# A decoder layer on one core: residuals added by TensorE in the accumulator bank, score maxima moved into the query rows by DMA, six extra matmuls and a moved epsilon

## The chip, the cores and the metric

The kernel runs on one core of a Trainium2 chip. The metric is the device time of one execution in microseconds (us). Times of one instruction are given in nanoseconds (ns) where that reads better. Engines are named as the profile names them: PE (TensorE), PEld (its weight loads), DVE (VectorE), ACT (ScalarE), POOL (GpSimd), SP (SyncE, which issues the DMAs here).

## What is computed

One decoder layer on x of 4 x 512 x 128 in float32, with a context of 4 x 77 x 128:

```python
x = layernorm(x + mamba2(x))                 # projection, causal conv of 4 taps, SSD scan, gate, W_out
x = layernorm(x + cross_attention(x, ctx))   # 16 heads of 8, 77 keys
x = layernorm(x + moe(x))                    # 8 experts of 256, top 2 of a softmax router
def layernorm(x): return (x - mean(x)) / sqrt(var(x) + 1e-5)
```

## The kernel before

The four rows of the batch go through one after the other. Row `b` has its tokens in `NT = 4` tiles of 128. A pass of the loop (`front(b, m)`, with `m = b - 1`) works on two rows at once: the scan and the first half of the attention of row `b`, and the second half of the attention and the whole mixture of experts of row `m`. Row 0 is a prologue without an `m`, passes 1 to 3 are the loop, and an epilogue finishes row 3 alone. Each engine runs its own program in order and waits on semaphores (`reach(engine, name, b, k)` waits until the k-th event `name` of row `b`), so the order of the code in each `@block` is the order on that engine.

The order of the work in a loop pass, which matters here:

1. `second_half(m, b)`: PE projects x of row `b`, then scores heads 8 to 15 of row `m` (`scores`, L476 to L482) with `values` between them. ACT takes the exponentials (`probability`, L766). DVE normalises row `m - 1`'s output, runs the nine conv taps (L1060) and then `divide` (L1205: two reciprocals of 128x256, two products).
2. `attention_out(m)` (L426): the output projection into PSUM bank F[0], then DVE adds the residual (`add_attention`, L1215, result `res[1]`), takes `statistics(1, m)`, POOL computes the reciprocal deviation (`deviation`, L1359: epsilon added at L1362, power at L1364), and DVE scales the four tiles (`normalise`, L1051 to L1056, in place in SBUF). Between them DVE runs `silu_x(2)`, on which PE's `x_by_tokens(b, 1)` waits. POOL runs, right behind `deviation(1, m)`, the decay mask of head 1 (L1378), two products for `ecs` (L1384) and the key copies (L1328).
3. `columns(m)` (L417): PE transposes the normalised tiles. Then come the state updates (L552), `logits(m)` (L401), and the 16 expert units (`unit`, L371; `down`, L389). Each unit is six matmuls of 512 columns and eight of 128 (a float32 matmul shows as two records). The units lie between the steps of row `b`: the scan's products (L571, L577), `W_out` (L588, bank F[1]), the first norm (`res[0]`, L1153), queries, key maxima, and the scores of heads 0 to 7.
4. Scores: `mt` holds, per head, minus the maximum of its scores as two rows (high and low part), heads in rows 0 to 15 and 16 to 31. `scores` adds it with a second matmul (L481) that picks the head's rows with a one-hot `sel`. The query tile `qst[:, g, :]` holds four heads of 32 rows each, of which rows 24 to 31 are kept out by zeros on the key side (`KEEP`, L1003).

`keep_busy(bank, n)` (L325) issues n matmuls of 512 columns whose result nobody reads. The epilogue and the prologue use it in waits. SP issues, per pass, the load of x in token order (L287), a copy of 64 rows (`lower_c`, L295) and the store.

Of the kernel before, what the change touches and what calls it, by code (L numbers as in the profile page):

```python
# [30 lines left out]
P = 128  # L31
# [5 lines left out]
NH = 2  # L37
# [12 lines left out]
IDENT, TRI, LAST, ONES, MQ, MK, KEEP, IND, SELC, IOTA = 0, 128, 256, 384, 512, 513, 514, 515, 531, 539  # L50
NCST = 547
# [3 lines left out]
def constants():  # L55
# [16 lines left out]
    c[:, IOTA:IOTA + E] = np.arange(E)  # L72
    return c


def decoder_kernel(nc, x_feat, x_tok, ctx_feat, small, cst, bo_row, w_in, w_out, wq, wk, wv, wo,
                   router, w1, v1, w2, bv_row, out):
    with ExitStack() as ctx:
# [97 lines left out]
        def xtok(h, c):  # L176
# [16 lines left out]
        c_low, stored, last_sum = sem("c_low"), sem("stored"), sem("last_sum")  # L193

# [15 lines left out]
            res0=1, res1=1, stat0=4, stat1=4, stat2=4, mv0=4, mv1=4, mv2=4,  # L210
# [55 lines left out]
        def _(sp):  # L266
# [18 lines left out]
            def load_tokens(b):  # L285
                reach(sp, "res0", b - 1, 1)
                sp.dma_start(xt[:, :, :], x_tok[:, b, :, :]).then_inc(ld_tok, 16)  # L287
# [8 lines left out]

            def store(b):
# [4 lines left out]
            lower_c(0)  # L302
            with sp.Fori(1, NB) as b:
                load_tokens(b)
                lower_c(b)
                store(b - 1)
# [11 lines left out]
        def _(pe):  # L318
# [107 lines left out]
            def attention_out(b):  # L426

                for t in range(NT):
                    if t % 2 == 0:
                        if isinstance(b, int):  # L430
# [3 lines left out]
                                   start=True, stop=True)  # L434
# [41 lines left out]
            def scores(b, h):  # L476
# [3 lines left out]
                pe.matmul(F[i][0:S, :], kst[:, h, :], qst[:, h // J, :], start=True, stop=False)  # L480
                pe.matmul(F[i][0:S, :], sel[:, h:h + 1].to_broadcast([P, S]), mt[:, :],  # L481
                          start=False, stop=True).then_inc(done["ksc"], 1)  # L482
# [32 lines left out]
            def front(b, m):  # L515
# [29 lines left out]
                if m is not None:  # L545
                    columns(m)
# [26 lines left out]
                for h in range(NH):  # L573
# [5 lines left out]
                    mm.then_inc(done["ydot"], 1)  # L579
                units(m, AT_GATE)  # L580
# [5 lines left out]
                for t in range(NT):  # L586
                    for h in range(NH):
                        mm = pe.matmul(F[1][:, t * D:(t + 1) * D], y1[:, h, t * P:(t + 1) * P],  # L588
                                       wout[:, h, :], start=(h == 0), stop=(h == NH - 1))
# [308 lines left out]
        def _(dve):  # L898
# [94 lines left out]
            def keys(g):  # L993

                dve.wait_ge(su["key32"], g + 1)
                if g:
# [7 lines left out]
                                  con[:, KEEP:KEEP + 1], None, ALU.mult).then_inc(su["key_in"], 1)  # L1004
# [21 lines left out]

            def statistics(k, b):
                if k == 2:
                    reach(dve, "yadd", b, E)
                else:  # L1030
                    reach(dve, f"res{k}", b, 1)
                for t in range(NT):
                    dve.bn_stats(bst[:, k, t, :], res[k][:, t, :]).then_inc(done[f"stat{k}"], 1)  # L1033
                for t in range(NT):
                    reach(dve, f"stat{k}", b, t + 1, alone=True)
                    dve.bn_aggr(mv[:, k, t, :], bst[:, k, t, :]).then_inc(done[f"mv{k}"], 1)  # L1036
# [431 lines left out]
```

## Time and profile before

| | us |
|---|---|
| median of 3 runs | 422.75 (422.02 to 424.59) |
| the profiled execution | 419.02 |
| its span, first to last instruction | 417.2 |
| PE busy in the span | 361.6 (87%) |
| DVE busy | 287.4 (69%) |
| ACT busy | 199.1 (48%) |
| POOL busy | 103.5 (25%) |

The span is what the views of the trace cover. The 1.8 us outside it are start and end of the program. The shares are means over stages with different limits, so they don't say which engine sets the end at a given place.

### The profile page before, as it was taken

The numbers are of one execution on the slowest core, as the hardware profiler recorded it, in microseconds if no ns is written. First come the engines' busy times: TensorE is split into PE (matmuls) and PEld (weight loads), VectorE is DVE, ScalarE is ACT, GpSimd is POOL, SyncE is SP. The second block draws the span as 40 slices with busy tenths as digits, with TensorE's granted clock in tenths as the row PEclk, the third lists the DMA queues.
The fourth block names the chain that finished last, engine by engine and source line by source line (L and its number), as shares of the span: only waits on it lengthen the run. The fifth ranks groups of instructions, "written<-read, shape, count | busy, mean of one in ns | idle before, by whom it ended". The sixth has DMA issues, their size and how long they took to land.

```text
span 417.2 us, 6624 instructions
## 1 busy us (share of the span) xinstructions
PE 361.6 (87%) x2078; PEld 270.6 (65%) x2078; DVE 287.4 (69%) x682; ACT 199.1 (48%) x462; POOL 103.5 (25%) x124
## 2 busy tenths in 40 slices
PE   7797868976989999939989999949999998989991
PEld 5576644355877785428877785438877774667881
DVE  4877486678988832986879642986979642566563
ACT  5775315782145466762154557752254565024440
POOL 5130441035041123151041213160041213102222
PEclk9999699986999999995999999986999999999999
DMA  8800000000000000100000000100000000000000
GB/s 275 326 3 6 21 0 0 2 13 1 2 3 0 0 2 0 63 0 0 0 0 0 0 0 0 63 0 0 0 0 0 0 0 25 2 0 2 1 2 25
DMA packets 4025, 8.71 MB, mean 21 GB/s; under 512 B 731, under 2 KB 1704, under 8 KB 3624
## 3 DMA queue, kind: packets, MB, share of 16 engines
q1 hardware_dynamic: 4008, 8.49, 5.8%
q8 instruction: 9, 0.15, 0.2%
q14 instruction: 8, 0.07, 0.0%
HBM read 6.92 MB, written 1.05 MB: 19 GB/s over the span
## 4 chain that ended last, share of the span: by engine, by line
PE 41%; DVE 34%; issue 10%; ACT 7%; POOL 4%; DMA 1%; DVEq 1%; POOLq 0%; ACTq 0%; SPq 0%
PE moe_y L397 9%; DVE smax L1183 6%; PE moe L381 5%; PE moe L382 4%; PE moe L385 4%; DVE stage L1015 3%; DVE res L1055 3%; DVE acc L1060 3%; PE front L490 2%; PE front L480 2%; PE front L552 2%; POOL rstd L1364 2%; PE front L495 2%; PE front L481 2%; DVE rsum L1210 2%
## 5 line engine op out<-in xcount | busy, mean ns | idle before, releaser
L397 PEld LDWEIGHTS moe_y<-w2s,stage 128*128 128x128 f32 x512 | 65.4, 191 | 11.5 <-ACT stage L722 7.3
L1342 POOL TENSOR_TENSOR res<-stage,res 128x512 f32<-128x512 f32 x31 | 39.7, 1281 | 132.2 <-ACT stage L722 132.2
L1015 DVE SCALAR_TENSOR_TENSOR stage<-stage,moe 128x512 f32<-128x512 f32 x64 | 43.8, 685 | 40.9 <-ACT stage L728 40.7
L728 ACT ACTIVATE stage<-moe 128x512 f32<-128x512 f32 x64 | 38.6, 602 | 66.3 <-PE moe L385 64.5
L397 PE MATMUL moe_y<-w2s,stage 128*128 128x128 f32 x512 | 68.1, 277 | 1.6 <-ACT stage L722 1.5
L381 PE MATMUL moe<-x2H,w1H 128*128 128x512 f32 x128 | 55.7, 435 | 2.0 <-DVE stage L1015 1.8
L722 ACT ACTIVATE stage<-moe_y,lg 128x128 f32<-128x128 f32 x124 | 35.5, 369 | 41.1 <-PE moe_y L397 31.2
L382 PE MATMUL moe<-x2H,w1L 128*128 128x512 f32 x128 | 51.9, 405 | 0.0
L385 PE MATMUL moe<-x2L,w1H 128*128 128x512 f32 x128 | 51.6, 403 | 0.0
L1020 DVE TENSOR_TENSOR stage<-stage,moe 128x512 f32<-128x512 f32 x64 | 44.0, 687 | 9.2 <-DVE stage L1015 7.1
L766 ACT ACTIVATE pr<-front 77x512 f32<-77x512 f32 x64 | 34.6, 595 | 12.2 <-PE front L481 12.1
L480 PE MATMUL front<-qst,kst 128*77 128x512 f32 x64 | 27.5, 430 | 4.2 <-ACT pr L766 3.5
L381 PEld LDWEIGHTS moe<-x2H,w1H 128*128 128x128 f32 x128 | 25.0, 195 | 9.4 <-DVE stage L1015 4.5
L1362 POOL TENSOR_SCALAR rstd<-mv 128x4 f32<-128x4 f32 x12 | 3.6, 297 | 108.0 <-DVE mv L1036 105.0
L385 PEld LDWEIGHTS moe<-x2L,w1H 128*128 128x128 f32 x128 | 24.8, 194 | 6.5 <-DVE x2L L1224 0.4
L382 PEld LDWEIGHTS moe<-x2H,w1L 128*128 128x128 f32 x128 | 25.0, 196 | 3.7
L1060 DVE SCALAR_TENSOR_TENSOR acc<-raw,cwh,acc 128x512 f32<-128x512 f32 x36 | 24.9, 750 | 3.4 <-ACT acc L757 3.2
L1055 DVE TENSOR_SCALAR res<-res,mv,rstd 128x128 f32<-128x128 f32 x32 | 17.7, 616 | 11.9 <-POOL rstd L1364 11.9
L1183 DVE TENSOR_REDUCE smax<-front 128x4 f32<-128x308 f32 x64 | 25.8, 471 | 0.0
L481 PE MATMUL front<-mt,sel 128*77 128x512 f32 x64 | 25.2, 394 | 0.0
L623 PE MATMUL front<-kst,qst 128*128 128x308 f32 x64 | 19.3, 362 | 3.6 <-DVE qst L1174 3.6
L1033 DVE BATCH_NORM_STATS2 bst<-res 128x6 f32<-128x128 f32 x44 | 9.6, 282 | 17.8 <-POOL res L1342 17.6
(211 smaller groups left out, 633.3 us busy)
## 6 DMA issues: line engine op xcount, KB each, us to landing
stage<-w SPq DMA_DIRECT2D x1, 1024.0 KB, 5.8
stage<-v SPq DMA_DIRECT2D x1, 1024.0 KB, 7.8
w2s<-w SPq DMA_DIRECT2D x1, 1024.0 KB, 9.8
xt<-x_tok SPq DMA_DIRECT2D x4, 256.0 KB, 3.0
xf<-x_feat SPq DMA_DIRECT2D x1, 768.0 KB, 5.4
out<-res SPq DMA_DIRECT2D x3, 256.0 KB, 2.5
pr<-xs SPq DMA_DIRECT2D x4, 128.0 KB, 2.2
gz<-w_in SPq DMA_DIRECT2D x1, 321.0 KB, 3.1
```

The source lines that it names most:

```text
L381: pe.matmul(M[k % 3][:, :], w1H[:, which, w], x2H[:, :], start=True, stop=False)
L382: pe.matmul(M[k % 3][:, :], w1L[:, which, w], x2H[:, :], start=False, stop=False)
L385: pe.matmul(M[k % 3][:, :], w1H[:, which, w], x2L[:, :], start=False, stop=True).then_inc(done["ab"], 1)
L397: mm = pe.matmul(Y[:, t * D:(t + 1) * D], mt_h[:, u % 3, t * P:(t + 1) * P], w2s[:, u, :], start=(u % FC == 0 and t == 0), stop=(u % FC == ...
L480: pe.matmul(F[i][0:S, :], kst[:, h, :], qst[:, h // J, :], start=True, stop=False)
L722: i = act.mul(ye[:, e % 2, t * D:(t + 1) * D], Y[:, t * D:(t + 1) * D], lg[:, 5, t, e:e + 1])
L728: act.activation(mt_u[:, u % 2, :], M[2 * u % 3][:, :], ACT.Tanh).then_inc(done["tanh_m"], 1)
L1015: dve.scalar_tensor_tensor(mt_u[:, u % 2, :], mt_u[:, u % 2, :], 1.0, a[:, :], ALU.add, ALU.mult).then_inc(done["moe_u"], 1)
L1020: dve.tensor_tensor(mt_h[:, u % 3, :], mt_u[:, u % 2, :], k[:, :], ALU.mult).then_inc(done["moe_h"], 1)
L1060: dve.scalar_tensor_tensor(acc[:, i, :], raw[:, i, k:k + L], cwh[:, TAPS * i + k:TAPS * i + k + 1], acc[:, i, :], ALU.mult, ALU.add).then_ ...
L1183: dve.tensor_reduce(smax[:, t, J * g:J * g + J], F[g][:, 0:J * S].rearrange("p (j s) -> p j s", j=J), AX.X, ALU.max).then_inc(done["tmax"], 1)
L1342: pool.tensor_tensor(res[2][:, :, :], ye[:, e % 2, :].rearrange("p (t d) -> p t d", t=NT), res[1 if e == 0 else 2][:, :, :], ALU.add).then ...
```

## The change

- **Residuals in the bank.** Four identity matmuls put the residual (`xt` for the first norm, `x1bo` for the second) into the bank, and the projection accumulates onto it. DVE's two additions of 128x512 are gone, and `statistics` and `normalise` read the bank in PSUM (`summed`). The identity matmuls stand ahead of `units(m, AT_GATE)` for the first norm, and at the head of `attention_out` for the second. `res[1]` is now written by `normalise` only.
- **Maxima as query rows.** For the heads of groups 1 to 3 (heads 4 to 15) SP copies the rows of `mt` by DMA into rows 24 and 25 of each head's 32 query rows: two DMAs per group, six per row of the batch, each 4 partitions of 2 KB. The key side has -1 in these rows (`MAXROW`), and the query weights and bias are padded with zeros there. The second matmul L481 stays for heads 0 to 3 only. PE waits for `max_rows[g]` ahead of heads 4, 8 and 12.
- **Six unread matmuls** per loop pass, `keep_busy(Y, 6)` ahead of `columns(m)`.
- **Epsilon** is added by DVE behind the statistics (`with_eps`), not by POOL. The aggregation follows each pair of `bn_stats`.

```diff
             def load_tokens(b):
-                reach(sp, "res0", b - 1, 1)
+                reach(sp, "wout_d", b - 1, 1)
...
+            def maxima_to_rows(b):
+
+                reach(sp, "mt_r", b, 1)
+                for g in range(1, G):
+                    for k in range(2):
+                        sp.dma_start(qst[24 + k:P:32, g, :].bitcast(F32),
+                                     mt[HA * k + J * g:HA * k + J * g + J, :].bitcast(F32)).then_inc(max_rows[g], 16)
...
             with sp.Fori(1, NB) as b:
                 load_tokens(b)
                 lower_c(b)
+                maxima_to_rows(b)
                 store(b - 1)
...
             def attention_out(b):
 
+                reach(pe, "bo_r", b, 1)
+                for t in range(NT):
+                    pe.matmul(F[0][:, t * D:(t + 1) * D], ident, x1bo[:, t, :], start=(t == 0), stop=False)
...
                     mm = pe.matmul(F[0][:, t * D:(t + 1) * D], att[:, t * P:(t + 1) * P], wos[:, :],
-                                   start=True, stop=True)
+                                   start=False, stop=(t == NT - 1))
...
                 reach(pe, "prob", b, h - 1)
-                pe.matmul(F[i][0:S, :], kst[:, h, :], qst[:, h // J, :], start=True, stop=False)
-                pe.matmul(F[i][0:S, :], sel[:, h:h + 1].to_broadcast([P, S]), mt[:, :],
-                          start=False, stop=True).then_inc(done["ksc"], 1)
+                g, j = divmod(h, J)
+                if g and j == 0:
+                    pe.wait_ge(max_rows[g], 32 * (b + 1))
+                mm = pe.matmul(F[i][0:S, :], kst[:, h, :], qst[:, g, :], start=True, stop=(g > 0))
+                if g == 0:
+                    mm = pe.matmul(F[i][0:S, :], sel[:, h:h + 1].to_broadcast([P, S]), mt[:, :],
+                                   start=False, stop=True)
+                mm.then_inc(done["ksc"], 1)
...
                 if m is not None:
+                    keep_busy(Y, 6)
                     columns(m)
...
                     mm.then_inc(done["ydot"], 1)
+                pe.wait_ge(ld_tok, 16 * (b + 1))
+                for t in range(NT):
+                    pe.matmul(F[1][:, t * D:(t + 1) * D], ident, xt[:, t, :], start=(t == 0), stop=False)
                 units(m, AT_GATE)
...
+            def with_eps(k, b):
+                reach(dve, f"mv{k}", b, NT)
+                dve.tensor_scalar(rstd[:, k, 0, :], mv[:, k, :, 1], EPS, None, ALU.add).then_inc(done[f"eps{k}"], 1)
+
+            def summed(k, t):
+
+                return res[2][:, t, :] if k == 2 else F[1 - k][:, t * D:(t + 1) * D]
+
             def statistics(k, b):
                 if k == 2:
                     reach(dve, "yadd", b, E)
-                else:
-                    reach(dve, f"res{k}", b, 1)
-                for t in range(NT):
-                    dve.bn_stats(bst[:, k, t, :], res[k][:, t, :]).then_inc(done[f"stat{k}"], 1)
-                for t in range(NT):
-                    reach(dve, f"stat{k}", b, t + 1, alone=True)
-                    dve.bn_aggr(mv[:, k, t, :], bst[:, k, t, :]).then_inc(done[f"mv{k}"], 1)
+                for t in range(NT):
+                    dve.bn_stats(bst[:, k, t, :], summed(k, t)).then_inc(done[f"stat{k}"], 1)
+                    if t % 2:
+                        for i in (t - 1, t):
+                            reach(dve, f"stat{k}", b, i + 1, alone=True)
+                            dve.bn_aggr(mv[:, k, i, :], bst[:, k, i, :]).then_inc(done[f"mv{k}"], 1)
+                with_eps(k, b)
...
                 for t in range(NT):
-                    dve.tensor_scalar(out[:, t, :], res[k][:, t, :], mv[:, k, t, 0:1], rstd[:, k, 1, t:t + 1],
+                    dve.tensor_scalar(out[:, t, :], summed(k, t), mv[:, k, t, 0:1], rstd[:, k, 1, t:t + 1],
...
-                dve.wait_ge(ld_tok, 16 * (b + 1))
-                dve.tensor_tensor(res[0][:, :, :], F[1][:, :].rearrange("p (t d) -> p t d", t=NT),
-                                  xt[:, :, :], ALU.add).then_inc(done["res0"], 1)
                 statistics(0, b)
...
             def add_attention(b):
                 reach(dve, "wo_d", b, 1)
-                reach(dve, "bo_r", b, 1)
-                dve.tensor_tensor(res[1][:, :, :], F[0][:, :].rearrange("p (t d) -> p t d", t=NT),
-                                  x1bo[:, :, :], ALU.add).then_inc(done["res1"], 1)
                 statistics(1, b)
...
             def deviation(k, b):
 
-                reach(pool, f"mv{k}", b, NT, alone=True)
-                pool.tensor_scalar(rstd[:, k, 0, :], mv[:, k, :, 1], EPS, None, ALU.add).then_inc(done[f"eps{k}"], 1)
-                reach(pool, f"eps{k}", b, 1)
+                reach(pool, f"eps{k}", b, 1, alone=True)
                 pool.tensor_tensor(rstd[:, k, 1, :], rstd[:, k, 0, :], half[:, :], ALU.pow).then_inc(done[f"rstd{k}"], 1)
```

## Rows read from the trace of the kernel before

**Rows 1.** The page: the span, and the chain that ended last, by engine.

```profile
span 417.2 us, 6624 instructions
PE 41%; DVE 34%; issue 10%; ACT 7%; POOL 4%; DMA 1%; DVEq 1%; POOLq 0%; ACTq 0%; SPq 0%
```

**Rows 2.** Windows: stretch, length, busy (x instructions) by engine, granted clock, DMA.

```profile
92.00:94.00 2.00, 1.11 (x4) 0.71 (x4) 0.78 (x1) 1.23 (x6) 1.93 (x2) 0.50 0.00 0
...
100.00:102.00 2.00, 2.00 (x14) 1.67 (x12) 1.22 (x6) 0.59 (x1) 0.00 (x0) 0.69 0.00 0
...
184.00:186.00 2.00, 0.00 (x0) 0.00 (x0) 2.00 (x3) 0.25 (x1) 2.00 (x3) 1.00 0.00 0
...
196.00:198.00 2.00, 2.00 (x10) 1.62 (x9) 1.02 (x3) 0.60 (x1) 0.00 (x0) 0.80 0.00 0
```

**Rows 3.** Timeline of DVE in pass 2: start, length, instructions, idle before.

```profile
179.82 0.69 DVE L1218 TENSOR_TENSOR res<-front,res 128x512 f32<-128x512 f32 x1
180.54 0.87 DVE L1033 BATCH_NORM_STATS2 bst<-res 128x6 f32<-128x128 f32 x4
...
181.62 0.66 DVE L1072 SCALAR_TENSOR_TENSOR xs<-xs,acc 128x512 f32<-128x512 f32 x1
183.59 4.03 DVE L1055 TENSOR_SCALAR res<-res,mv,rstd 128x128 f32<-128x128 f32 x4 [1.32 <-POOL rstd L1364]
...
212.03 1.99 DVE L1055 TENSOR_SCALAR x<-res,mv,rstd 128x128 f32<-128x128 f32 x4
```

**Rows 4.** Timeline of POOL beside it, in pass 2.

```profile
181.87 0.50 POOL L1362 TENSOR_SCALAR rstd<-mv 128x4 f32<-128x4 f32 x1 [4.79 <-DVE mv L1036]
...
183.46 1.26 POOL L1378 TENSOR_TENSOR dd<-dd,con 128x512 f32<-128x512 f32 x1
```

**Rows 5.** Line L1055 alone: duration min/median/max in ns, first and last start.

```profile
L1055 DVE TENSOR_SCALAR res<-res,mv,rstd x32: 339/348/1300, 93.2 to 414.5; 128x128 f32<-128x128 f32 x32
```

**Rows 6.** Timelines of DVE and of POOL in the prologue.

```profile
21.14 1.12 DVE L1098 TENSOR_SCALAR raw<-front,scb 128x128 f32<-128x128 f32 x4
...
21.78 1.27 POOL L1378 TENSOR_TENSOR dd<-dd,con 128x512 f32<-128x512 f32 x1 [1.94 <-ACT dd L789]
```

**Rows 7.** Timeline of PE in pass 2, from the transposes of the second norm.

```profile
187.68 1.12 PE L423 MATMUL front<-con,res 128*128 128x128 f32 x4 [4.62 <-DVE res L1055]
...
191.48 1.88 PE L404 MATMUL moe_y<-wr,rsum 128*128 128x8 f32 x8
193.21 0.77 PE L381 MATMUL moe<-x2H,w1H 128*128 128x512 f32 x1
...
197.73 1.95 PE L571 MATMUL front<-dd,raw 128*128 128x128 f32 x16
...
214.07 0.66 PE L599 MATMUL front<-con,x 128*128 128x128 f32 x4 [0.99 <-DVE x L1055]
```

**Rows 8.** Timeline of PE in pass 2, a piece of the scores with their units.

```profile
242.63 1.05 PE L397 MATMUL moe_y<-w2s,stage 128*128 128x128 f32 x8
243.44 0.47 PE L480 MATMUL front<-qst,kst 128*77 128x512 f32 x1
243.75 0.39 PE L481 MATMUL front<-mt,sel 128*77 128x512 f32 x1
243.98 0.39 PE L480 MATMUL front<-qst,kst 128*77 128x512 f32 x1
```

**Rows 9.** Timelines of ACT in pass 2 and in row 0, and of PE in row 0.

```profile
234.99 0.59 ACT L873 ACTIVATE mt<-front 32x512 fp32r<-32x512 f32 x1 [2.51 <-PE front L630]
...
61.67 0.59 ACT L873 ACTIVATE mt<-front 32x512 fp32r<-32x512 f32 x1 [8.79 <-PE front L630]
...
65.05 0.46 PE L480 MATMUL front<-qst,kst 128*77 128x512 f32 x1 [0.20 <-ACT pr L766]
```

**Rows 10.** DMA issues: size each, median us to landing.

```profile
pr<-xs SPq DMA_DIRECT2D x4, 128.0 KB, 2.2
```

**Rows 11.** Timeline of PE in the epilogue.

```profile
366.11 0.66 PE L423 MATMUL front<-con,res 128*128 128x128 f32 x4 [0.41 <-DVE res L1055]
```

More of the change, by code:

```diff
@@ L48 @@
 NSMALL = 29
-IDENT, TRI, LAST, ONES, MQ, MK, KEEP, IND, SELC, IOTA = 0, 128, 256, 384, 512, 513, 514, 515, 531, 539
-NCST = 547
+IDENT, TRI, LAST, ONES, MQ, MK, KEEP, IND, SELC, IOTA, MAXROW = 0, 128, 256, 384, 512, 513, 514, 515, 531, 539, 547
+NCST = 548
 WZ, WX, WDT = 0, 256, 640
@@ L72, in constants @@
     c[:, IOTA:IOTA + E] = np.arange(E)
+    c[:, MAXROW] = -1.0 * ((r == 24) | (r == 25))
     return c
@@ L193, in decoder_kernel @@
         c_low, stored, last_sum = sem("c_low"), sem("stored"), sem("last_sum")
+        max_rows = [sem(f"max_rows{g}") for g in range(G)]
         su = {n: sem(f"su_{n}") for n in (
@@ L209, in decoder_kernel @@
             conv=9, xs_r=3, gz_r=2, bw_r=6, m_r=2, s_r=6, y1_r=2,
-            res0=1, res1=1, stat0=4, stat1=4, stat2=4, mv0=4, mv1=4, mv2=4,
+            stat0=4, stat1=4, stat2=4, mv0=4, mv1=4, mv2=4,
             norm0=4, norm1=4, norm2=4, x1l=1, qh_r=2, qc_r=2, qst_r=4, tmax=16, msplit=3,
@@ L302, in _ @@
             lower_c(0)
+            maxima_to_rows(0)
             with sp.Fori(1, NB) as b:
@@ L588, in front @@
                         mm = pe.matmul(F[1][:, t * D:(t + 1) * D], y1[:, h, t * P:(t + 1) * P],
-                                       wout[:, h, :], start=(h == 0), stop=(h == NH - 1))
+                                       wout[:, h, :], start=False, stop=(t == NT - 1 and h == NH - 1))
                 mm.then_inc(done["wout_d"], 1)
@@ L1003, in keys @@
                 dve.tensor_scalar(kc[:, :, g, :], kst0.rearrange("p (b s) -> p b s", b=NB),
-                                  con[:, KEEP:KEEP + 1], None, ALU.mult).then_inc(su["key_in"], 1)
+                                  con[:, KEEP:KEEP + 1], con[:, MAXROW:MAXROW + 1],
+                                  ALU.mult, ALU.add).then_inc(su["key_in"], 1)
             def values_in():
@@ L1049, in last_expert @@
                     dve.bn_aggr(mv[:, 2, t, :], bst[:, 2, t, :]).then_inc(done["mv2"], 1)
+                with_eps(2, b)
             def normalise(k, b, out):
@@ L1425, with padded @@
     a = {k: np.asarray(v) for k, v in inputs.items()}
+    def padded(w):
+        w = w.copy()
+        w[..., np.arange(HA * 32) % 32 >= 24] = 0.0
+        return w
     heads = np.arange(HA).reshape(G, J)
@@ L1437 @@
         np.broadcast_to(a["L0_attn_D_skip"], (P, NH)),
-        a["L0_xattn_bq"][stacked].reshape(G, P).T,
+        padded(a["L0_xattn_bq"][stacked]).reshape(G, P).T,
         a["L0_xattn_bk"][stacked].reshape(G, P).T,
@@ L1450 @@
         "w_out": a["L0_attn_W_out"].T.reshape(NH, P, D).transpose(1, 0, 2),
-        "wq": a["L0_xattn_Wq"].T[:, stacked],
+        "wq": padded(a["L0_xattn_Wq"].T[:, stacked]),
         "wk": a["L0_xattn_Wk"].T[:, stacked],
```

## The prediction

> **What bounds the kernel now.** I read the page first. Its chain is 41% PE and 34% DVE [rows 1], so neither engine alone sets the end, and each edit has to be priced at its place. Then I read the timelines of the four engines over pass 2 (about 161 to 254 us), because three loop passes make most of the span. They show three kinds of stretch.
>
> - From 161 to 188 us DVE leads. Its conv taps, `divide`, the residual addition at 179.82, statistics, silu and the norm follow each other, and the reader is to see that the norm at 183.59 takes 4.03 us for four instructions [rows 3], though the same line takes 0.34 us at best and 1.30 at worst [rows 5]. POOL runs products of 1.26 us right beside it [rows 4], and each of the four takes about as long as one of those.
> - From 187.7 to 197.7 PE runs at half its clock. The windows give the granted clock as 1.00 while PE is idle from 184 to 186, and at 0.80 from 196 to 198, on its way back [rows 2]; a half is 1.2 GHz of 2.4. PE had idled 4.62 us ahead of the transposes at 187.68 [rows 7].
> - From 197.7 to the end of the pass PE has work nearly all the time: matmuls of 512 columns start 0.23 us apart (243.75, 243.98), and eight records of `down` take 0.81 us until the next start (242.63 to 243.44) [rows 8]. Here every matmul counts, with a wait of 0.99 us for the first norm at 214.07 [rows 7].
>
> **The change part by part.** I work out pass 2 as a timetable, and take pass 3 as the same.
>
> *Epsilon on DVE.* POOL's L1362 took 0.50 us at 181.87 [rows 4], since DVE's silu ran from 181.62 to 182.28 [rows 3]. Behind the change DVE needs one more instruction of 4 elements, some 0.2 us with its wait (an estimate between nothing and the 0.5 us of POOL's row), and POOL's power still starts only when silu is over. So this buys about 0.1 us for the third norm, where POOL has nothing else, and nothing for the second. The aggregations are only reordered: 0.
>
> *Addition of the second residual.* DVE's 0.69 us at 179.82 goes [rows 3]. PE pays with four identity matmuls, eight records, 0.81 us by `down` [rows 8]. They lie in PE's wait for `att_r`: the second product of `divide` comes about 1 us after PE has nothing else, so they cost nothing. Without this cover they would cost 0.8 us. With 0.2 us for epsilon against it, silu ends and the norm starts 0.55 us earlier. Reading PSUM: the nearest row is L1098, tensor_scalar of the same 128x128 from PSUM, four in 1.12 us [rows 6], and the same line from SBUF has a median of 0.348 us [rows 5]. I take no difference for the norm. `bn_stats` from PSUM has no row. From SBUF four take 0.87 us [rows 3]; I bound the four by 0.87 and 1.12 us and take 0.87. The upper bound costs 0.25 us for each of the eight norms that now read PSUM, 2.0 us in all. The Trainium skill ("VectorE: DVE Perf Modes", the section on the TRN2 errata) gives a fixed 58 cycles for SBUF sources and 120 for PSUM sources, at 0.96 GHz, so 65 ns more per instruction. By it the eight DVE instructions of a norm would pay 0.5 us, eight norms 4.2 us, and the time would be 405.2 in place of 401.0. The row of L1098 beside L1055 does not show this difference, so I stay with the rows.
>
> *The second norm without POOL in its way.* In the prologue L1098 runs from 21.14 to 22.26 while POOL's product L1378 starts at 21.78 and takes 1.27 us [rows 6], and its four instructions take 1.12 us, not longer. So an instruction with a PSUM source goes beside POOL where one from SBUF waits it out. 4.03 us become 1.12: 2.9 us less. The norm then ends near 184.2 instead of 187.6. What is late next is the queue of DVE behind it: gates, decay products and `x2L`, after which ACT copies and the logits start. That distance is kept: 187.62 to 191.48 [rows 3, 7], 3.86 us.
>
> *Six unread matmuls.* At 0.23 us they take 1.4 us, and they start when `x_by_tokens(1)` ends, near 182.6, so they end near 184.0 and hide in the wait for the norm. At half clock they would take 2.6 us. PE's wait of 4.62 us [rows 7] shrinks to some 0.2. I take it that the clock stays at 1.00. From the norm's end to L571 it is now 197.73 - 187.62 = 10.1 us. At full clock: 3.86 until the logits, 0.87 for them (half of 191.48 to 193.21), twelve matmuls of 512 columns at 0.23 us, 2.8, and 0.2 us of waiting for DVE in unit 1, 7.7 us. Gain 2.4 us.
>
> *First residual.* Its four identity matmuls stand in the stretch that PE bounds, and cost 0.8 us. Against this, PE's small waits there (0.2 us twice) and the 0.99 us at 214.07 go: DVE saves the 0.69 us addition, and the norm at 212.03 takes 1.12 instead of 1.99 us [rows 3], for POOL's addition ran beside it. DVE's chain from L571 (router, `y1`, units 2 and 3, weights, statistics, unit 4, norm) comes to 15.9 us and PE's to 15.8, against 214.07 - 197.73 = 16.3 now. Gain 0.45 us.
>
> *Maxima by DMA.* Twelve matmuls a row less. Heads 4 to 7 lie between units where PE bounds: 4 x 0.23 = 0.93 us gained. Heads 8 to 15 lie where ACT (exponentials and copies of the taps) and then DVE lead. PE's results come about 0.6 us earlier, but DVE's taps arrive at `divide` no earlier: 0 in passes 2 and 3. In pass 1, whose DVE waited for PE there, I take 0.4. The six DMAs: SP's queue has nothing ahead of them but `lower_c`, long done, and only the store behind them, which is due later. The maxima are ready at 235.6 (234.99 + 0.59) [rows 9], and head 4 starts near 243.4 [rows 8]: 7.9 us of cover against 2.2 us for a copy inside SBUF [rows 10], even if the first pair needs 1 us to issue. In row 0 the cover is 65.05 - 62.26 = 2.8 us [rows 9], just enough; a miss costs up to 1 us once, and DVE bounds that stretch anyway.
>
> **Sum.** Passes 2 and 3: 0.1 + 0.55 + 2.9 + 2.4 + 0.45 + 0.93 = 7.3 us each, 14.6. Pass 1: its clock was low at 92 and on its way back from 100 to 102 [rows 2], so of the 2.4 us only 0.4 are there. It has no third norm ahead of it: 0.4 + 0.55 + 2.9 + 0.4 + 0.45 + 0.93 = 5.6. Prologue: the addition, 0.7, less what the half clock there keeps, 0.6 us. Epilogue: scores and the addition bring the norm 1.4 us forward, but the eighteen unread matmuls behind `wo_d` then bind PE, so the transposes at 366.11 [rows 11] come 0.9 earlier, and the last epsilon gives 0.1: 1.0 us. Together 21.8 us. From the profiled execution, 419.02 (span 417.2 [rows 1] and 1.8 around it), that is 397.2. The median of the runs shown is 3.7 us above it, and I take the same distance: 422.75 - 21.8 = 401.0 us.
>
> **Rivals.**
>
> - *The clock falls all the same.* In pass 1 it was at 0.50 from 92 us on [rows 2], before PE's long wait, so light work alone doesn't hold it. Between the state updates and the logits PE will wait some 1.5 us, as DVE is late. If it falls, 2.4 + 2.4 + 0.4 = 5.2 us are not gained, 406.2. If it falls before the six matmuls, they end 1.4 us behind the norm in each pass, 4.2 us more: 410.4.
> - *The norm from PSUM still waits for POOL*, because its output is in SBUF. Then 3 x 2.9 = 8.7 us stay, 409.7, and with the clock 414.9. Against it stands L1098 [rows 6]. The Trainium skill ("SBUF — State Buffer", the section on the two separate sides) says that the lock concerns VectorE in a mode with two ports or with two SBUF inputs, and this norm would be neither.
> - *Slower: the maxima come late.* PE would wait ahead of head 4 in all four rows, with exponentials, units and `values` behind it. For the gain of 21.8 us to be lost it has to wait 5.5 us more in each, so the first pair has to land 13 us behind `mt_r`, six times the 2.2 us [rows 10]. Landing at 16 us gives 401 + 4 x 8 = 433. Nothing in the trace speaks for it.
>
> **How the numbers follow.** The forecast (398 to 404.5) gets 0.62. The clock's fall gets 0.22, PSUM's norm behind POOL 0.08, late maxima 0.02, and a larger gain than summed 0.06, for instance where PE's clock also stays up in the prologue. The predicted time is the first's, 401.0. Range: 396 below, as the terms taken at their more favourable ends give 4 to 5 us more, and 410 above, which takes in the clock's rival and the bound for `bn_stats`. About 1% is what a measurement of this kernel can tell. More than 1% faster means under 418.5: 0.95; within 1% 0.03; slower 0.02.
>
> **What would show it.** The second norm's row in pass 2 near 1.1 us beside POOL's products; no row at L1218 and L1153; eight identity records each in front of the two projections; granted clock 1.00 from the transposes to L571, and that stretch 7.7 us; heads 4 to 7 with one matmul each and no wait ahead of head 4; passes of some 85 us instead of 92.5. It would be wrong if the clock falls, if DVE's reads of PSUM are slow, or if PE stands ahead of heads 4, 8 or 12.

## The result and the profile after

| | before | after |
|---|---|---|
| median | 423.67 us (422.02 to 425.18, 4 runs) | 405.17 us (401.24 to 407.05, 4 runs) |
| ratio | | 0.9552, 95% interval 0.947 to 0.9634 |
| profiled execution | 419.02 us | 401.24 us |
| its span | 417.2 us | 399.4 us |

The forecast was 401.0 with a range of 396 to 410. The profiled executions differ by 17.8 us, where the sum said 21.8. The page of the kernel after, its span and the chain that ended last:

```profile
span 399.4 us, 6715 instructions
PE 51%; DVE 27%; issue 8%; ACT 8%; POOL 3%; DVEq 1%; POOLq 0%; ACTq 0%
```

The share of DVE in the chain fell from 34% [rows 1] to 27%, and that of PE grew from 41% to 51%. The timeline of DVE in pass 2 answers to [rows 3]:

```profile
160.16 0.49 DVE L1064 BATCH_NORM_STATS2 bst<-res 128x6 f32<-128x128 f32 x2 [5.83 <-POOL res L1370]
...
163.06 1.11 DVE L1089 TENSOR_SCALAR res<-res,mv,rstd 128x128 f32<-128x128 f32 x4 [1.27 <-POOL rstd L1390]
...
176.02 0.49 DVE L1064 BATCH_NORM_STATS2 bst<-front 128x6 f32<-128x128 f32 x2 [0.21 <-PE front L448]
176.43 0.37 DVE L1068 BATCH_NORM_AGGREGATE mv<-bst 128x2 f32<-128x6 f32 x2
176.71 0.46 DVE L1064 BATCH_NORM_STATS2 bst<-front 128x6 f32<-128x128 f32 x2
177.09 0.37 DVE L1068 BATCH_NORM_AGGREGATE mv<-bst 128x2 f32<-128x6 f32 x2
177.50 0.17 DVE L1054 TENSOR_SCALAR rstd<-mv 128x4 f32<-128x4 f32 x1
...
179.23 1.36 DVE L1089 TENSOR_SCALAR res<-front,mv,rstd 128x128 f32<-128x128 f32 x4 [0.97 <-POOL rstd L1390]
180.51 1.27 DVE L1100 SCALAR_TENSOR_TENSOR gz<-gz,moe 128x512 f32<-128x512 f32 x2
...
203.10 1.36 DVE L1089 TENSOR_SCALAR x<-front,mv,rstd 128x128 f32<-128x128 f32 x4
```

and of POOL, for [rows 4]:

```profile
177.81 1.31 POOL L1390 TENSOR_TENSOR rstd<-rstd,half 128x4 f32<-128x4 f32 x1 [4.68 <-DVE rstd L1054]
179.10 1.29 POOL L1404 TENSOR_TENSOR dd<-dd,con 128x512 f32<-128x512 f32 x1
180.35 2.50 POOL L1410 TENSOR_TENSOR pr<-pr 64x512 f32<-64x512 f32 x2
```

The reader is to see that the second norm takes 1.36 us instead of 4.03, right beside POOL's product at 179.10, which keeps its length. The addition of 0.69 us is gone. The timeline of PE answers to [rows 7]:

```profile
153.60 0.64 PE L510 MATMUL front<-pr,con 128*32 128x512 f32 x4
...
178.80 1.64 PE L342 MATMUL moe_y<-xfH,winH 128*128 128x512 f32 x6
180.65 0.66 PE L435 MATMUL front<-con,res 128*128 128x128 f32 x4 [0.21 <-DVE res L1089]
181.24 1.53 PE L573 MATMUL front<-raw,bw 128*64 128x128 f32 x12
184.35 1.03 PE L416 MATMUL moe_y<-wr,rsum 128*128 128x8 f32 x8 [1.58 <-ACT rsum L769]
...
188.39 1.95 PE L592 MATMUL front<-dd,raw 128*128 128x128 f32 x16
...
204.51 0.66 PE L623 MATMUL front<-con,x 128*128 128x128 f32 x4
...
233.89 0.71 PE L498 MATMUL front<-qst,kst 128*77 128x512 f32 x2
```

PE waits 0.21 us for the norm, where it waited 4.62, and 1.58 us ahead of the logits. Heads 4 and 5 have one matmul each and no wait ahead of them. The windows (columns as in [rows 2]) give the clock, first in row 0's scores, then in pass 2:

```profile
66.00:68.00 2.00, 0.92 (x2) 0.29 (x2) 1.69 (x12) 1.66 (x4) 0.00 (x0) 0.99 0.29 100
68.00:70.00 2.00, 1.74 (x10) 0.90 (x14) 1.87 (x3) 0.00 (x0) 0.00 (x0) 0.50 0.09 35
70.00:72.00 2.00, 2.00 (x13) 0.30 (x5) 0.00 (x0) 0.00 (x0) 0.00 (x0) 0.65 0.00 0
...
182.00:184.00 2.00, 0.77 (x8) 0.53 (x5) 2.00 (x6) 0.38 (x1) 1.68 (x3) 1.00 0.00 0
184.00:186.00 2.00, 1.65 (x11) 1.57 (x12) 1.39 (x6) 0.20 (x1) 1.53 (x6) 1.00 0.00 0
186.00:190.00 4.00, 3.99 (x25) 3.22 (x24) 2.87 (x6) 1.32 (x3) 0.00 (x0) 1.00 0.00 0
```

In pass 2 it stays at 1.00. In row 0 it falls to 0.50 at 68 us, where it stayed up in the trace of before.

**Where 17.8 us came from.** I cut both traces at the first `values` matmul of each row. Before: 68.61, 157.51, 250.05 and 342.41. After: 68.78, 153.60, 239.56 and 325.51. So the prologue is 0.2 us longer (less than it varies between executions, see below), pass 1 takes 84.8 instead of 88.9, pass 2 86.0 instead of 92.5, pass 3 86.0 instead of 92.4, and the rest 73.9 instead of 74.8.

Pass 2 by pieces:

| piece of pass 2 | before, us | after, us | forecast | measured |
|---|---|---|---|---|
| first `values` to the third norm | 9.35 | 9.46 | -0.1 | +0.11 |
| to the second norm | 16.73 | 16.17 | -0.55 | -0.56 |
| second norm | 4.03 | 1.36 | -2.9 | -2.7 |
| its end to the scan's products | 10.1 | 7.8 | -2.4 | -2.3 |
| to the transposes of the first norm | 16.34 | 16.12 | -0.45 | -0.22 |
| to the next first `values` | 35.98 | 35.05 | -0.93 | -0.93 |

### The profile page after: what moved, and what is told of

Read it like the earlier page. It is cut to its first block, busy times and chain, and to the rows that moved or that the text cites. A ratio compares the mean times of both kernels' runs of the same rounds, so it can differ in the third digit from the quotient of the medians.

```text
span 399.4 us, 6715 instructions
## 1 busy us (share of the span) xinstructions
PE 354.3 (89%) x2112; PEld 268.2 (67%) x2112; DVE 277.1 (69%) x686; ACT 196.8 (49%) x462; POOL 100.7 (25%) x112
## 4 chain that ended last, share of the span: by engine, by line
PE 51%; DVE 27%; issue 8%; ACT 8%; POOL 3%; DVEq 1%; POOLq 0%; ACTq 0%
PE moe_y L409 11%; PE moe L393 6%; PE moe L394 6%; PE moe L397 5%; DVE smax L1214 5%; DVE acc L1094 3%; PE front L510 2%; PE front L498 2%; PE front L515 2%; DVE stage L1040 2%; PE front L612 2%; PE moe L342 2%; PE front L342 2%; DVE qst L1205 2%; DVE rsum L1241 2%
## 5 line engine op out<-in xcount | busy, mean ns | idle before, releaser
L393 PE MATMUL moe<-x2H,w1H 128*128 128x512 f32 x128 | 54.1, 423 | 1.8 <-DVE stage L1040 1.7
L394 PE MATMUL moe<-x2H,w1L 128*128 128x512 f32 x128 | 50.8, 397 | 0.0
L397 PE MATMUL moe<-x2L,w1H 128*128 128x512 f32 x128 | 50.7, 396 | 0.0
L1390 POOL TENSOR_TENSOR rstd<-rstd,half 128x4 f32<-128x4 f32 x12 | 13.1, 1090 | 96.3 <-DVE rstd L1054 96.3
L498 PE MATMUL front<-qst,kst 128*77 128x512 f32 x64 | 25.6, 436 | 7.4 <-ACT pr L790 6.4
L393 PEld LDWEIGHTS moe<-x2H,w1H 128*128 128x128 f32 x128 | 24.2, 189 | 8.2 <-DVE stage L1040 4.0
L397 PEld LDWEIGHTS moe<-x2L,w1H 128*128 128x128 f32 x128 | 24.0, 188 | 6.2 <-DVE x2L L1252 0.4
L498 PEld LDWEIGHTS front<-qst,kst 128*77 128x77 f32 x64 | 8.7, 146 | 20.5 <-ACT pr L790 17.7
L1404 POOL TENSOR_TENSOR dd<-dd,con 128x512 f32<-128x512 f32 x8 | 10.3, 1284 | 35.6 <-ACT dd L813 35.6
L647 PEld LDWEIGHTS front<-kst,qst 128*128 128x128 f32 x64 | 11.7, 200 | 9.6 <-DVE qst L1205 5.2
```

The source lines that it names most:

```text
L393: pe.matmul(M[k % 3][:, :], w1H[:, which, w], x2H[:, :], start=True, stop=False)
L394: pe.matmul(M[k % 3][:, :], w1L[:, which, w], x2H[:, :], start=False, stop=False)
L397: pe.matmul(M[k % 3][:, :], w1H[:, which, w], x2L[:, :], start=False, stop=True).then_inc(done["ab"], 1)
L498: mm = pe.matmul(F[i][0:S, :], kst[:, h, :], qst[:, g, :], start=True, stop=(g > 0))
```

## The experiments

Each kernel was timed in rounds with the kernel before on the same chip. The ratio is to that. First four, to undo one part at a time and to see the spread.

**The changed kernel again.**

> The changed kernel again, nothing edited. Its four times so far spread from 401.24 to 407.05 us, with a mean granted clock of 0.982 in the fastest and 0.968 to 0.971 in the others. Theory: the spread is the clock alone, so executions at 0.97 are 3 to 5 us longer than those at 0.98, and the traced passes differ only where the granted clock is 0.50; a pass is 86.0 us from one first `values` to the next. Rival: the spread comes from elsewhere (start, DMAs), then time and mean clock don't go together. Expected median 403 to 406.

402.03 us (401.50 to 406.85), ratio 0.9541 (0.9459 to 0.9623). Three executions at a mean clock of 0.982 took 401.5 to 402.2 us, one at 0.968 took 406.85. So time and mean clock go together here. The traced execution (402.22 us) has a prologue of 69.58 us and passes of 84.9, 86.0 and 86.0 us. The kernel before spreads too: 419.1 to 420.6 us at 0.953 to 0.957, and up to 424.85 at 0.937 to 0.945.

**Without the six unread matmuls.**

```diff
                 if m is not None:
-                    keep_busy(Y, 6)
                     columns(m)
```

> The changed kernel without the six unread matmuls ahead of the transposes of the second norm. Theory A (they hold the clock): the granted clock falls to 0.50 in that stretch in the passes, some 10 us as before, and each pass is 2.3 us longer, 7 us in all. Rival B (the shorter norm holds it, since PE now idles there 1.8 us without them instead of 4.6): clock stays at 1.00, the transposes come 0.2 us earlier as nothing stands ahead of them, and the time is the same within 1%.

403.81 us (403.17 to 405.85), ratio 0.9546 (0.9494 to 0.9599), which can't be told from the kernel with them (0.9541). Both theories missed a part. The clock does fall, but briefly, as the windows of its pass 2 show:

```profile
183.00:185.00 2.00, 0.39 (x4) 0.19 (x3) 1.60 (x5) 1.24 (x5) 2.00 (x3) 1.00 0.00 0
185.00:187.00 2.00, 2.00 (x11) 1.75 (x11) 2.00 (x4) 0.60 (x1) 2.00 (x3) 0.57 0.00 0
187.00:189.00 2.00, 1.78 (x11) 1.41 (x9) 1.60 (x6) 0.59 (x1) 1.41 (x4) 0.58 0.00 0
189.00:191.00 2.00, 2.00 (x13) 1.72 (x13) 1.03 (x5) 0.53 (x2) 0.92 (x5) 1.00 0.00 0
```

The state updates (L572) then take 2.82 us instead of 1.53, but PE would have waited there for DVE and ACT: it waits 0.22 us ahead of the logits instead of 1.58. The passes 2 and 3 take 86.04 and 85.95 us, as with the six. So theory A falls for these two passes: they are as short without the six.

Pass 1 is another matter. It takes 87.54 us instead of 84.87. The clock was at 0.50 from 69 to 76 us in row 0, which is ahead of the place of the six, and again from 103 to 107 us, on the units. The kernel with the six shows this second stretch too, in one of its three traces (below). But all six executions without them lie at a mean clock of 0.962 to 0.966 and from 403.2 us up, where 6 of the 14 executions with them, over all rounds, reach 0.982 and 401.2 to 402.4 us. Whether the six do something in pass 1 stays open.

**With the residuals added by DVE again**, all else as changed: the identity matmuls out, the two additions of 128x512 and their semaphores back, statistics and norms on `res[0]` and `res[1]`.

```diff
-                return res[2][:, t, :] if k == 2 else F[1 - k][:, t * D:(t + 1) * D]
+                return res[k][:, t, :]
```

> The changed kernel with the residuals added by DVE from PSUM into SBUF as before, statistics and norms reading SBUF; all else stays. Theory (the norm from PSUM goes beside POOL): the second norm takes 4.0 us again instead of 1.36, the addition is back with 0.7 us, so a pass is 3.3 us longer, less the 0.2 us that PSUM reads cost, and PE idles 3 us longer there, so that the clock may fall in spite of the six matmuls (2.3 us more). 9 to 10 us over the changed kernel with the clock held, 16 without. Rival (POOL's queue was only in the way because of its own epsilon instruction): the norm stays near 1.4 us from SBUF too, and only the addition's 0.7 us a norm comes back, 3 to 5 us.

420.54 us (417.37 to 422.61), ratio 0.9966 (0.9919 to 1.0013): nearly the whole gain is gone. The timeline of DVE in its pass 2, the second norm:

```profile
186.07 4.05 DVE L1085 TENSOR_SCALAR res<-res,mv,rstd 128x128 f32<-128x128 f32 x4 [0.97 <-POOL rstd L1392]
```

With epsilon on DVE and a source in SBUF the norm takes 4.05 us. That refutes the rival, and it is the source that decides while POOL's products run. Where POOL is idle, a norm from SBUF is short too: the third norm in the kernel after, at 163.06, takes 1.11 us. The clock was low from 98 to 109, 190 to 194 and 275 to 290 us in spite of the six, but its 39.5 us at half clock are not more than the 41.6 us of the kernel before. The medians differ by 420.54 - 402.03 = 18.5 us. In the traces the three passes take 16.1 us more (90.8, 89.8 and 92.3 instead of 84.9, 86.0 and 86.0). Of these, 8.1 are the second norms themselves, 4.05 instead of 1.36 us each. 5.4 lie between the norm's end and the scan's products: 10.7 us in pass 1 and 10.3 in pass 3 instead of 7.8, with the clock low. In pass 2 this stretch takes 7.8 us, as in the changed kernel, behind a norm just as long. The last 2.6 us lie in the pieces that hold the two additions.

**With the second matmul for all 16 heads**, no DMAs of the maxima.

```diff
-                mm = pe.matmul(F[i][0:S, :], kst[:, h, :], qst[:, g, :], start=True, stop=(g > 0))
-                if g == 0:
-                    mm = pe.matmul(F[i][0:S, :], sel[:, h:h + 1].to_broadcast([P, S]), mt[:, :],
-                                   start=False, stop=True)
+                mm = pe.matmul(F[i][0:S, :], kst[:, h, :], qst[:, g, :], start=True, stop=False)
+                mm = pe.matmul(F[i][0:S, :], sel[:, h:h + 1].to_broadcast([P, S]), mt[:, :],
+                               start=False, stop=True)
```

> The changed kernel with the maxima added by a second matmul for all 16 heads, and no DMAs of them. Theory: heads 4 to 7 cost 0.93 us a pass in the stretch that PE bounds, 2.8 us in three passes, while row 0 gains back 1.4 us where the sparser scores let the clock fall at 68 us, and the epilogue loses 0.9: 2 to 3 us slower. Rival: the thinner scores let the clock fall elsewhere too, in executions that are not traced, then leaving the matmuls in holds the clock and the kernel is as fast or faster than the changed one, with a smaller spread.

407.70 us (406.83 to 409.83), ratio 0.9658 (0.9597 to 0.972). That is 5.7 us over the changed kernel's median in the same rounds, 402.03, and twice the theory's, but only 2.5 and 3.3 us over its other two medians (405.17 and 404.41), so the size is uncertain. Its passes 2 and 3 take 88.14 and 88.16 us, 2.2 more. 0.92 of them lie where forecast (36.0 instead of 35.05 us in the last piece). The other 1.27 us lie between the norm and the scan's products, by the clock. In row 0, on the other hand, nothing is low after the scores: its first `values` matmul starts at 67.83 us instead of 68.78. Windows of its pass 2:

```profile
184.00:186.00 2.00, 1.03 (x9) 1.06 (x10) 1.62 (x7) 0.59 (x1) 1.39 (x4) 1.00 0.00 0
186.00:188.00 2.00, 2.00 (x7) 1.55 (x8) 0.85 (x3) 0.71 (x2) 0.58 (x4) 0.65 0.00 0
188.00:190.00 2.00, 2.00 (x6) 1.59 (x5) 0.91 (x2) 0.54 (x1) 0.00 (x0) 0.50 0.00 0
190.00:192.00 2.00, 2.00 (x18) 1.90 (x16) 1.71 (x5) 0.06 (x1) 0.00 (x0) 0.99 0.00 0
```

Here the low stretch lies on the units, where PE bounds, and costs 1.27 us. In the kernel without the six it lay on the transposes and state updates, where PE had a wait to give, and cost under 0.1 us (7.88 instead of 7.79). I can't show that the second matmuls cause it: the changed kernel has the same low stretch in other executions (below).

Then each part alone on the kernel before, and the order of the statistics.

**The changed kernel with all aggregations behind the four bn_stats.**

```diff
                 for t in range(NT):
                     dve.bn_stats(bst[:, k, t, :], summed(k, t)).then_inc(done[f"stat{k}"], 1)
-                    if t % 2:
-                        for i in (t - 1, t):
-                            reach(dve, f"stat{k}", b, i + 1, alone=True)
-                            dve.bn_aggr(mv[:, k, i, :], bst[:, k, i, :]).then_inc(done[f"mv{k}"], 1)
+                for t in range(NT):
+                    reach(dve, f"stat{k}", b, t + 1, alone=True)
+                    dve.bn_aggr(mv[:, k, t, :], bst[:, k, t, :]).then_inc(done[f"mv{k}"], 1)
```

> The changed kernel with the aggregations behind all four bn_stats again, epsilon still on DVE. In the changed kernel statistics take 1.44 us from the first bn_stats to the last aggregation, before 1.16 to 1.25. Theory: the pairwise order costs 0.25 us each time (the second aggregation of a pair waits for the bn_stats just ahead of it), so this is 0.25 us faster for the second and third norm in each pass, 0.5 us a pass, 1.5 us over the passes, 2 us with the rest. Rival: reading PSUM is what makes statistics longer, then nothing changes.

402.07 us (399.75 to 405.39), ratio 0.9499 (0.9433 to 0.9565). The traces settle it better than the medians. The timeline of DVE in its pass 2:

```profile
175.47 0.89 DVE L1064 BATCH_NORM_STATS2 bst<-front 128x6 f32<-128x128 f32 x4 [0.21 <-PE front L448]
176.28 0.37 DVE L1067 BATCH_NORM_AGGREGATE mv<-bst 128x2 f32<-128x6 f32 x4
```

1.18 us to the last aggregation, from the same bank, against 1.44 in the pairwise order (176.02 to 177.46). Its passes take 85.40 us instead of 85.96, 0.56 less, and the executions at the high clock 399.8 us instead of 401.5 to 402.2. The theory holds, the rival falls.

**The kernel before with the six unread matmuls alone.**

> The kernel before with the six unread matmuls alone. Theory (PE's idle time decides, and the norm's length sets it): PE idles 4.6 us ahead of the transposes, 3.2 with the six, the clock still falls there in most passes, and the time is 0 to 5 us less than before, since a pass in which it holds is 2.4 us shorter. Rival (six matmuls are what holds the clock): it stays at 1.00 in all three passes, 5 to 7 us less.

422.10 us (421.59 to 423.34), ratio 0.997 (0.9932 to 1.0008): no difference that can be measured. In its trace the clock is low from 190 to 201 us in pass 2, in spite of them, and only from 289 to 293 in pass 3. The passes take 90.0, 92.6 and 91.5 us. The rival falls. Its prologue is that of the kernel before, instruction by instruction, and takes 70.94 us instead of 68.61: so much does the prologue vary between executions.

**The kernel before with the residuals in the bank alone.**

> The kernel before with the residuals in the bank alone (no six, 16 second matmuls, epsilon on POOL, aggregations in the old order). Theory (the shorter norm carries both its own 2.7 us and the clock): passes of 86.8 to 87.5 us, second norm 1.4 us beside POOL's products, 14 to 16 us less than before. Rival (the six matmuls are needed for the clock): passes of 89 us, 9 to 10 us less.

408.59 us (407.55 to 409.71), ratio 0.9647 (0.9607 to 0.9687), 15.3 us less than before, within the theory's 14 to 16. Passes of 86.4, 86.6 and 87.9 us. The timeline of DVE in its pass 2, the second norm:

```profile
183.78 1.36 DVE L1081 TENSOR_SCALAR res<-front,mv,rstd 128x128 f32<-128x128 f32 x4 [1.32 <-POOL rstd L1384]
```

and of POOL beside it:

```profile
183.65 1.26 POOL L1398 TENSOR_TENSOR dd<-dd,con 128x512 f32<-128x512 f32 x1
184.87 2.50 POOL L1404 TENSOR_TENSOR pr<-pr 64x512 f32<-64x512 f32 x2
```

The clock is low from 185 to 189 us, where PE has waits to give, and not for the ten microseconds of the kernel before. So in pass 2 the stretch from the norm's end to the scan's products is 7.8 us, without one unread matmul. In passes 1 and 3 it is 8.9 and 9.1 us (before 8.0 and 9.9), so the shorter norm alone doesn't bring the clock's part in each pass.

**The kernel before with the maxima by DMA alone.**

> The kernel before with the maxima by DMA (epsilon stays on POOL, old order, DVE adds the residuals). Theory: 0.93 us a pass in the units, 0.9 in the epilogue, and in row 0 a loss of 1.4 where the clock falls: 2 to 3 us less than before. Rival: sparser scores let the clock fall in further places and give it back, 0. Second rival, larger: 4 us or more, if the order of the scores' ends matters beyond the matmuls' own time.

417.05 us (416.01 to 419.30), ratio 0.9854 (0.9808 to 0.99): 6.9 us less, more than the theory. Passes 2 and 3 take 89.6 and 89.3 us. 0.95 us of the 3 lie in the last piece (35.03 instead of 35.98). 2.0 us lie between the norm and the scan's products, where the clock is low from 192 to 199 us, seven and not ten. The place of the low stretch again makes this part. What moves it there is open. The traced execution is also the slowest of the four (419.30 us), no faster than the traced one of before (419.02): its prologue takes 72.3 us instead of 68.6 and its pass 1 92.2 instead of 88.9, with the clock low from 100 to 114 us. So the traces don't account for the 6.9 us of the medians. The kernel with the residuals undone holds the maxima by DMA as well, and yet was no faster than the kernel before (0.9966). Its passes of 90.8, 89.8 and 92.3 us differ by where the clock falls in each, so without the shorter norm this part's gain comes and goes with the low stretch.

Then what could make a better kernel.

**More unread matmuls**, on the old order of the statistics:

```diff
                 if m is not None:
+                    keep_busy(Y, 5)
                     logits(m)
...
                     scores(b, h)
+                    if m is None and h >= J:
+                        keep_busy(M[2], 1)
                     units(m, at_score(h))
                 if m is None:
+                    keep_busy(M[2], 4)
                     sums(1)
```

> The changed kernel in the old order of statistics, with more unread matmuls: five ahead of the logits (PE waits 1.6 us there), one behind each score of heads 4 to 7 of row 0, and four ahead of row 0's `values`, where the clock fell at 68 us. Theory (sparse matmuls in row 0's scores and the two light places around the second norm decide about the clock): the low stretches at 67 to 72 us and, in the executions near 405 us, those in the passes go. Every execution then lies near 398 to 400 us, with a mean clock of 0.985 or more. Rival (unread matmuls there don't matter, the spread has another cause): two groups of times again, 400 and 404 to 405.

399.29 us (398.16 to 402.32), ratio 0.9455 (0.9407 to 0.9503). In row 0 the windows now read

```profile
66.00:68.00 2.00, 1.99 (x8) 1.16 (x9) 1.74 (x11) 1.41 (x3) 0.00 (x0) 1.00 0.35 118
68.00:70.00 2.00, 1.99 (x18) 0.69 (x18) 1.62 (x2) 0.00 (x0) 0.00 (x0) 1.00 0.04 15
```

and pass 1 takes 83.46 us instead of 84.73 without them (the kernel with the old order): the 1.3 us of row 0's half clock are back. Five of six executions lie within 398.2 and 400.0 us, one at a clock of 0.973 took 402.3. The spread is smaller and not gone.

**The same without the six.**

> The same without the six unread matmuls ahead of the transposes. Theory (the six do not bind, since DVE sets the time from the norm to the logits): as fast as with them, within 1 us in the passes, or with a low stretch of 3.4 us that DVE's chain hides. Rival (the six hold the clock where it costs): 2 us a pass slower, 4 to 6 us in all.

400.19 us (398.18 to 407.18), ratio 0.9459 (0.9414 to 0.9504). No measurable difference in the medians: six of the seven executions take 398.18 to 401.00 us. But the seventh, which is the traced one, takes 407.18 us at a mean clock of 0.959, more than any of the six with them (402.32 at most). Its passes take 85.9, 86.5 and 87.8 us. One execution of seven doesn't show that the six prevent such cases, nor that they don't.

**The changed kernel once more**, in the same rounds as the last two.

> The changed kernel unedited, for its spread: two groups of times, near 402 and near 405 to 407 us, with clocks of 0.982 and 0.968. Median 402 to 406.

404.41 us (402.05 to 407.42), ratio 0.9557 (0.9503 to 0.9611). This time the traced execution took 405.30 us, and it shows where such an execution loses. Windows of passes 1, 2 and 3:

```profile
100.00:104.00 4.00, 4.00 (x16) 3.30 (x16) 1.88 (x6) 0.72 (x2) 1.09 (x5) 0.61 0.01 2
186.00:190.00 4.00, 2.95 (x17) 2.51 (x17) 2.54 (x10) 1.30 (x3) 1.97 (x7) 1.00 0.00 0
...
276.00:280.00 4.00, 4.00 (x21) 3.42 (x21) 2.74 (x7) 0.60 (x1) 0.00 (x0) 0.70 0.00 0
```

Its passes 1 and 3 took 86.47 and 87.24 us instead of 84.82 and 85.96, and pass 2, at a clock of 1.00, 85.98. So the clock falls in single passes, behind PE's light stretch ahead of the logits, though the six matmuls are there. This is the rival of the prediction, in part of the executions.

**`low_columns` ahead of the decay products**, with the unread matmuls of above, but two ahead of the logits:

```diff
                     normalise(1, m, res[1])
                     gate()
+                    low_columns(m)
                 reach(dve, "gdot", b, 1)
...
-                if m is not None:
-                    low_columns(m)
```

> The first of these (old order, unread matmuls, but two ahead of the logits, not five) with DVE's `low_columns` moved ahead of its two decay products. Theory (DVE's queue of gates, decay products and x2L sets the 3.8 us from the norm's end to the logits): logits come 1.2 us earlier in each pass, 3 to 3.6 us in all, 395 to 397 us. Rival (PE's own chain or ACT's copies bind behind it, or the decay products then come late for the scan's products): less than 1 us.

396.43 us (395.13 to 398.18), ratio 0.9381 (0.9334 to 0.9427), the fastest of all, 2.9 us under the median of the kernel with more unread matmuls. The timeline of DVE in its pass 2:

```profile
177.99 1.28 DVE L1103 SCALAR_TENSOR_TENSOR gz<-gz,moe 128x512 f32<-128x512 f32 x2
179.46 0.69 DVE L1254 TENSOR_TENSOR x2L<-front,x2H 128x512 fp32r<-128x512 f32 x1 [0.19 <-ACT x2H L771]
180.06 1.27 DVE L1153 TENSOR_TENSOR dd<-dd,front 128x512 f32<-128x512 f32 x2
```

The passes take 84.45 us instead of 85.37, 0.92 less and not 1.2: DVE now waits 0.19 us for ACT's `x2H`, and PE is ready for the scan's products right behind. The theory holds with a smaller size. It also has two unread matmuls ahead of the logits and not five, which no run tells apart from the moved `low_columns`.

**One stretch in every trace.** The time from the end of the second norm to the scan's products shows whether the clock's part was gained. The kernel with `low_columns` moved is left out, since its order differs.

| kernel | second norm, us | passes 1, 2, 3, us |
|---|---|---|
| before | 4.03 | 8.0, 10.1, 9.9 |
| before, six unread matmuls | 4.05 | 9.1, 10.2, 9.1 |
| before, maxima by DMA | 4.03 | 10.9, 8.1, 7.8 |
| changed, residuals undone | 4.05 | 10.7, 7.8, 10.3 |
| before, residuals in the bank | 1.36 | 8.9, 7.8, 9.1 |
| changed, with the result | 1.36 | 7.8, 7.8, 7.8 |
| changed, again | 1.36 | 7.8, 7.8, 7.8 |
| changed, once more | 1.36 | 9.1, 7.8, 9.0 |
| changed, without the six | 1.36 | 9.0, 7.9, 7.8 |
| changed, second matmuls back | 1.36 | 9.1, 9.1, 8.8 |
| changed, old order | 1.36 | 7.8, 7.8, 7.8 |
| more unread matmuls | 1.36 | 7.7, 7.7, 7.7 |
| the same, without the six | 1.36 | 10.2, 8.9, 10.1 |

With the long norm 3 of 12 passes come to 8.0 us or less, with the short one 16 of 27. So the short norm goes with a short stretch more often, and neither it nor the six guarantee one.

## Why the prediction was right, and where it was not

The direction, the range and the main mechanism, the norm beside POOL, held. The clock's part came out in the traced execution for a reason that was not the one given, and it is not there in every execution. Step by step:

- *The second norm without POOL in its way.* Right as a mechanism. The row of L1098 [rows 6] carried it, and the residuals alone and the residuals undone show it from both sides (1.36 and 4.05 us). The size was off: 1.36 us, not 1.12. The row I took has one operand per partition, the norm has two. From PSUM one instruction of the norm takes 0.40 us, from SBUF 0.34, while L1132, the former L1098, still takes 0.34 from PSUM. The instructions of L1089 in the kernel after, by tile (min, median and max in ns, first and last start):

```profile
L1089 DVE TENSOR_SCALAR x<-front,mv,rstd x16: 398/400/409, 42.8 to 290.0; 128x128 f32<-128x128 f32 x16
L1089 DVE TENSOR_SCALAR res<-front,mv,rstd x16: 398/402/411, 93.3 to 348.0; 128x128 f32<-128x128 f32 x16
L1089 DVE TENSOR_SCALAR res<-res,mv,rstd x16: 337/341/347, 163.1 to 396.7; 128x128 f32<-128x128 f32 x16
```

  I said "I take no difference for the norm". It is 0.24 us a norm. At the second norm all of it shows in the pass.
- *The Trainium skill's rule against the change* ("VectorE: DVE Perf Modes", the TRN2 errata): by the fixed part of its formula 65 ns more an instruction from PSUM. The formula also has a term of the size divided by the factor of the mode, which I left out. For the norm the fixed part came near (61 ns measured), for `bn_stats` not: 281 ns from PSUM, 276 from SBUF. I weighed it by one row that was not of the same form, and threw it out whole. That the 405.2 us by this rule lie beside the median of 405.17 is chance: the executions above the traced 401.24 us have a lower mean clock (0.968 to 0.971, not 0.982), which the rule says nothing of.
- *"The aggregations are only reordered: 0."* Wrong. The pairwise order costs 0.26 us each time, as the kernel with the old order shows, and 0.56 us a pass. This turned the gain of 0.1 from epsilon at the third norm into a loss of 0.11. At the second norm -0.56 came out for -0.55 by luck, as errors cancel. Against the sum stand 0.27 us of the pairwise order and 0.27 of the power: it did not start "only when silu is over" but at 177.81, while silu ran (177.57 to 178.25), and then took 1.31 us instead of 1.04. For it stands epsilon, which the sum had as a cost of 0.2 us, and which came out 0.45 us shorter than POOL's with its wait.
- *The six matmuls.* The stretch came out as summed (7.8 us for 7.7), for the wrong reason. "I take it that the clock stays at 1.00" gave them the credit. Alone they bring nothing that can be measured (0.997), and without them passes 2 and 3 are as long. Nor does the shorter wait of PE decide by itself: behind the long norm the stretch took 7.8 us in some passes, and behind the short one 8.9 to 10.2 in others (table above). The cause of the clock's part stays open.
- *The rival of the clock* is real in part of the executions: the median is 405.17, while the traced execution took 401.24. I had added the 3.7 us by which the median of before lies over its profiled run, and for the kernel after that distance was 3.9. That was luck: in its other two rounds it was -0.2 and -0.9 us. Without it the sum gave 397.2 us for the traced execution, 4.0 too few.
- *Prologue and pass 1.* "0.6 us" gained was 0.2 lost, and pass 1 gained 4.1 instead of 5.6. The prologue's figure can't be judged by single executions, as that of the kernel before took 68.6 us in one and 70.9 in another. Row 0's scores have no units between them, and with one matmul a head the clock was low on the first `values` in six of seven traces; with the residuals undone it stayed at 1.00. What follows in pass 1 takes 1.3 us longer. This term I did not have at all. With the second matmuls, or with unread ones in their place, no trace has it low there.
- *First residual.* -0.22 instead of -0.45. The transposes start at 204.51, 0.16 us after PE could have started them (the `down` before them starts at 203.54 and takes 0.81), so the slower norm can be at most 0.16 us of the difference. PE's wait of 0.37 us for ACT at 201.15 was not in my chain.
- *Maxima.* Right: 0.93 us a pass, no wait ahead of head 4. The rival of late DMAs fell. In row 0 PE waited 0.19 us ahead of head 4, for ACT, not for the DMA.
- *Epilogue.* Right: 0.9 for 1.0.

So of the 4.0 us between forecast and measurement in the traced executions, 2.3 lie in prologue and pass 1 (0.8 and 1.5), and 1.6 in passes 2 and 3 (0.7 and 0.9); the last 0.1 is the epilogue's.

## What to carry to other kernels

Before pricing an instruction on VectorE in SBUF, look at what GpSimd does beside it: here a tensor_scalar of 0.34 us took about as long as GpSimd's products of 1.26 us beside it, and with its source in PSUM it took 0.40. A removed matmul can cost time where PE is otherwise light: here the next matmuls ran at half clock in most traces. And a low clock costs only where PE has no wait to give. Unread matmuls should be tried by taking them out again: here the sum gave six the credit for 2.4 us a pass, and the kernel without them was as fast as far as the runs can tell. A gain that hangs on the clock needs more than one trace: here it was there in some passes and executions and not in others.

## What the runs showed of the hardware

- tensor_scalar of 128x128 in float32 with two operands per partition takes 0.40 us from PSUM and 0.34 from SBUF; with one operand 0.34 from PSUM. `bn_stats` shows no such difference (281 and 276 ns).
- Two `bn_aggr` right behind two `bn_stats` cost 0.26 us more for four tiles than four behind four (1.44 and 1.18 us).
- The clock may fall or not at the same place of the same kernel: 401.5 us at a mean of 0.982, 406.85 at 0.968, on one chip. Over its 14 executions 0.982 goes with 401.2 to 402.4 us and 0.964 to 0.975 with 404.2 to 407.4. The mean alone doesn't give the time: the kernel without the six took 403.2 us at 0.966. What decides it from one execution to the next stays open.
- A GpSimd power of 128x4 took 1.31 us beside a DVE scalar_tensor_tensor with two sources in SBUF (at 177.81), and 1.02 at 161.94, where DVE waited for it.
- A DMA of four partitions of 2 KB takes SP 0.5 us to issue, and four in a row take 2.21. The row of the first four in row 0, on SP:

```profile
62.24 2.21 SPq L304 DMA_DIRECT2D qst<-mt  x4
```
